# Bias and square sums with small stationary weights on four column parts, rows gathered in three banks and transposed to keys

## The diff under test

The bias weights, with zeros around them, become the stationary operand (128 x 32), and normalised fp32 x moves, 384 columns a matmul. Four duos at a time go to the four 32-wide column parts, at `tile_position=(0, 32 * q)`. The window of `wb_slots` is shifted so that a group of four fills 8 of 32 rows in each part and the other rows add zero; four groups fill one PSUM bank, twelve groups three banks. The square sums go the same way into a fourth bank, with `ones_slots`. ScalarE copies each full bank to `bias_rows`, TensorE transposes it in pieces to keys, and ScalarE and VectorE write `bias` from there. VectorE and ScalarE go over two duos an instruction. The loops of this phase are written out.

```diff
-        x_sq = sb("x_sq", [P, DEEP, 2, N], BF16)
-        x_hi = sb("x_hi", [P, DEEP, 2 * N], F32R)
-        x_lo = sb("x_lo", [P, DEEP, 2 * N], F32R)
+        x_sq = sb("x_sq", [P, 4, 2, UW], BF16)
+        bias_rows = sb("bias_rows", [P, 3, UW])
...
-        BIAS_A, BIAS_B, NORM2, TURN = 0, 3 * BANK, 6 * BANK, 2
-        bias_ps = [[ps[:, c:c + N * 2 * H].rearrange("p (i e h) -> p e h i", e=2, h=H)[:, e, :, :] for e in range(2)]
-                   for c in (BIAS_A, BIAS_B)]
-
-
-        bias_parts = ((1, slice(0, JB), slice(0, JB)), (1, slice(JB, P), slice(0, JB)), (0, slice(0, P), slice(0, P)))
-
-        def bias_tile(n, rows):
-            return bias[rows, :, 2 * n, :]
+        TURN, NORM2_BANK, KEYS_A, KEYS_B = 2, 3, 4, 6
+        norm2_ps = bank[:, NORM2_BANK, 0:UW]
+        assert DUOS == BLOCKS * 4 * DEPTH and 2 * DUOS // 4 <= E
+
+
+        def rows_of_bias(b):
+
+            return bank[:, b, 0:UW]
+
+        def by_query(first, keys):
+
+            return bank[keys, first:first + 2, 0:UW].rearrange("p r (t h) -> p h t r", h=H)
+
+        def bias_tile(u, rows):
+            return bias[rows, :, u, :].rearrange("p h (t r) -> p h t r", r=2)
...
+        def duo_pair(g, half):
+
+            first = 4 * DEPTH * (g // DEPTH) + g % DEPTH + 2 * DEPTH * half
+            return x_all[:, :].rearrange("p (d w) -> p d w", w=2 * PAIR)[:, first:first + DEPTH + 1:DEPTH, :]
...
-            def cut(d, four):
-
-                after(act, p_norm, d + 1)
-                after(act, p_bias, d - 3)
-                pixels = duo(d).rearrange("p (r n) -> p r n", r=2)
-                act.activation(both_rows(x_hi, four), pixels, ACT.Copy).then_inc(p_hi, 1)
-                act.activation(x_sq[:, four, :, :], pixels, ACT.Square).then_inc(p_sq, 1)
-
-            for four in range(DEEP):
-                cut(four, four)
-            with act.Fori(0, DUOS // DEEP - 1) as k:
-                for four in range(DEEP):
-                    cut(DEEP * k + (DEEP + four), four)
-            act.wait_ge(p_bias, DUOS)
-            for n, rows, keys in bias_parts:
-                act.activation(bias_tile(n, rows), bias_ps[n][0][keys, :, :], ACT.Identity,
-                               bias=mask_add[rows, n:n + 1], scale=mask_f[rows, n:n + 1]).then_inc(bias_hi, 1)
+            def rows_out(eng, b):
+
+                eng.wait_ge(p_bias, DEPTH * (b + 1))
+                eng.activation(bias_rows[:, b, :], rows_of_bias(b), ACT.Copy).then_inc(p_rows, 1)
+
+            def squares_of(g, half):
+
+                act.wait_ge(p_norm, 2 * g + half + 1)
+                after(act, p_sums, 2 * g + half - 3)
+                act.activation(x_sq[:, 2 * (g % 2) + half, :, :], duo_pair(g, half), ACT.Square).then_inc(p_sq, 1)
+
+            for g in range(BLOCKS * DEPTH):
+                for half in range(2):
+                    squares_of(g, half)
+                if g % DEPTH == DEPTH - 1 and g > DEPTH:
+                    rows_out(act, g // DEPTH - 1)
+            rows_out(act, BLOCKS - 1)
+            act.wait_ge(keys_mm, 1)
+            for u in range(2):
+                act.activation(bias_tile(u, slice(0, P)), by_query(KEYS_A, slice(0, P)), ACT.Identity,
+                               bias=mask_add[:, 0:1], scale=mask_f[:, 0:1]).then_inc(bias_ok, 1)
...
-            dve.wait_ge(a_hi, 2)
-            dve.tensor_tensor(wb_split[:, :, 1, :], wb_in[:, :, :], wb_split[:, :, 0, :].bitcast(F32), ALU.subtract).then_inc(w_lo, 1)
+            dve.tensor_copy(wb_slots[:, E - 2 * H:E], wb_in[:, :, :].rearrange("p j h -> p (j h)")).then_inc(w_slots, 1)
...
-            def normalise(d):
-                dve.tensor_scalar(duo(d), duo(d), ch_mean[:, 0:1], ch_rstd[:, 0:1], ALU.subtract, ALU.mult).then_inc(p_norm, 1)
-
-            def low(d, four):
-                after(dve, p_hi, d + 1)
-                dve.tensor_tensor(both_rows(x_lo, four), duo(d).rearrange("p (r n) -> p r n", r=2),
-                                  both_rows(x_hi, four).bitcast(F32), ALU.subtract).then_inc(p_lo, 1)
+            def normalise(g, half):
+                pixels = duo_pair(g, half)
+                dve.tensor_scalar(pixels, pixels, ch_mean[:, 0:1], ch_rstd[:, 0:1], ALU.subtract, ALU.mult).then_inc(p_norm, 1)
 
             dve.wait_ge(p_flat, DUOS // 2)
-            normalise(0)
+            normalise(0, 0)
+            normalise(0, 1)
             dve.wait_ge(gram_sb, 4)
             chain(dve.tensor_tensor(gram[:, :, :], gram4[:, :, :], gram4[:, :, :], ALU.mult))
             dve.wait_ge(consts, CONSTS)
             dve.tensor_reduce(squares[0:C, 0:H], gram[:, :, :], AX, ALU.add).then_inc(squares_ok, 1)
-            with dve.Fori(0, DUOS // DEEP - 1) as k:
-                for four in range(DEEP):
-                    normalise(DEEP * k + (four + 1))
-                    low(DEEP * k + four, four)
-            for four in range(DEEP):
-                if four + 1 < DEEP:
-                    normalise(DUOS - DEEP + four + 1)
-                low(DUOS - DEEP + four, four)
-
-
+            for g in range(1, BLOCKS * DEPTH):
+                for half in range(2):
+                    normalise(g, half)
...
-            dve.wait_ge(p_bias, DUOS)
-            dve.tensor_reduce(bound[:, 0:1], ps[:, NORM2:NORM2 + NP * K3], AX, ALU.max).then_inc(bound_part, 1)
-
-            def bias_whole(m):
-                n, rows, keys = bias_parts[m]
-                part = bias_tile(n, rows)
-                dve.wait_ge(bias_hi, 3 if n == 0 else 2)
-                dve.scalar_tensor_tensor(out=part, in0=bias_ps[n][1][keys, :, :], scalar=mask_f[rows, n:n + 1], in1=part,
-                                         op0=ALU.mult, op1=ALU.add).then_inc(bias_ok, 1)
+            dve.wait_ge(p_sums, 2 * BLOCKS * DEPTH)
+            dve.tensor_reduce(bound[:, 0:1], norm2_ps, AX, ALU.max).then_inc(bound_part, 1)
...
-            for m in range(3):
-                bias_whole(m)
-            dve.wait_ge(bias_ok, 3)
-            dve.tensor_copy(bias[:, :, 1, :], bias[:, :, 0, :]).then_inc(bias_ok, 1)
+            dve.wait_ge(keys_mm, 2)
+            for half in range(2):
+                rows = slice(JB * half, JB * (half + 1))
+                dve.tensor_scalar(bias_tile(2, rows), by_query(KEYS_B, slice(0, JB)), mask_f[rows, 1:2], mask_add[rows, 1:2],
+                                  ALU.mult, ALU.add).then_inc(bias_ok, 1)
...
-            pe.wait_ge(w_lo, 1)
+            pe.wait_ge(w_slots, 1)
+            pe.wait_ge(scaled_w, 1)
             pe.wait_ge(p_flat, DUOS // 2)
 
-            def bias_duo(d, four):
-                after(pe, p_lo, d + 1)
-                w = wb_split[:, :, :, :].rearrange("p j e h -> p j (e h)")
+            def bias_group(g):
+                b, slot = divmod(g, DEPTH)
+                w = wb_slots[:, 2 * H * (DEPTH - 1 - slot):2 * H * (DEPTH - 1 - slot) + E]
+                for half in range(2):
+                    pe.wait_ge(p_norm, 2 * g + half + 1)
+                    for q in range(2 * half, 2 * half + 2):
+                        last = pe.matmul(rows_of_bias(b)[E * q:E * (q + 1), :], w,
+                                         duo(4 * DEPTH * b + DEPTH * q + slot),
+                                         start=(slot == 0), stop=(slot == DEPTH - 1), tile_position=(0, E * q))
+                last.then_inc(p_bias, 1)
+
+            def norm2_group(g):
+                groups = BLOCKS * DEPTH
+                for half in range(2):
+                    pe.wait_ge(p_sq, 2 * g + half + 1)
+                    for two in range(2):
+                        q = 2 * half + two
+                        last = pe.matmul(norm2_ps[E * q:E * (q + 1), :], ones_slots[:, E - 2 - 2 * g:2 * E - 2 - 2 * g],
+                                         x_sq[:, 2 * (g % 2) + half, two, :], start=(g == 0), stop=(g == groups - 1),
+                                         tile_position=(0, E * q))
+                    last.then_inc(p_sums, 1)
+
+            def to_keys(b, part):
+                pe.wait_ge(p_rows, b + 1)
+                first, keys = ((KEYS_A, slice(0, P)), (KEYS_B, slice(P, N)))[part]
                 for r in range(2):
-                    for col, keys, rows in ((BIAS_A, slice(0, P), slice(0, P)), (BIAS_B, slice(P, N), slice(0, JB))):
-                        dst = ps[rows, bass.ds(col + 8 * H * d, 8 * H)].rearrange("p (j r w) -> p r j w", j=2, r=2)[:, r, :, :]
-                        for n, part in enumerate((x_hi, x_lo)):
-                            pe.matmul(dst, both_rows(part, four)[:, r, keys], w, start=(n == 0), stop=(n == 1))
-                after(pe, p_sq, d + 1)
-                pixels = x_sq[:, four, :, :].rearrange("p r n -> p (r n)")
-                for k in range(K3):
-                    last = pe.matmul(ps[:, bass.ds(NORM2 + 2 * K3 * d + 2 * k, 2)], pixels[:, k * P:(k + 1) * P], ones_duo[:, :],
-                                     start=True, stop=True)
-                last.then_inc(p_bias, 1)
-
-            with pe.Fori(0, DUOS // DEEP) as k:
```

(48 more changed lines are left out.)

## The program it belongs to

```python
def _L0_conv_ref(pairwise_repr, mask, w_q, w_k, w_v, w_g, b_g, w_b, w_o):
    B, N, D, H, DH = (1, 192, 64, 4, 32)
    x = pairwise_repr
    bias = jnp.einsum('bijd,dh->bhij', x, w_b)
    q = jnp.einsum('brnd,dhe->brhne', x, w_q.reshape(d, h, dh))
    k = jnp.einsum('brnd,dhe->brhne', x, w_k.reshape(d, h, dh))
    v = jnp.einsum('brnd,dhe->brhne', x, w_v.reshape(d, h, dh))
    scores = jnp.einsum('brhie,brhje->brhij', q, k) * scale + bias[:, None]
    scores = jnp.where(mask[:, None, None, None, :], scores, jnp.float32(-1000000000.0))
    attn = jax.nn.softmax(scores, axis=-1)
    o = jnp.einsum('brhij,brhje->brhie', attn, v)
    o = o.transpose(0, 1, 3, 2, 4).reshape(b, n, n, h * dh)
    gates = jax.nn.sigmoid(x @ w_g + b_g)
    return o * gates @ w_o

x = x + _L0_conv_ref(_gn(x), ...)      # x: (1, 192, 192, 64) fp32; _gn: group norm, 32 groups
```

## The kernel as it stood

| what | before |
|---|---|
| median of 3 runs | 740.78 us (740.52 to 741.82) |
| the profiled execution's own time | 740.72 us |
| its span in the profile | 738.9 us |
| busy, share of the span: TensorE, VectorE, ScalarE, GpSimd | 90%, 77%, 70%, 49% |
| TensorE busy from 60 to 125 us | all 65 us |
| VectorE busy, ScalarE busy, from 100 to 105 us | 3.29 us, 3.45 us of 5 |
| granted TensorE clock from 55 to 140 us; from 145 us on | 0.50; 1.00 |

### Its profile

How to read it: one execution, slowest core, us unless ns; L and a number is a source line. 1 busy time by engine, 2 the same in 40 slices (tenths; PEclk the granted TensorE clock), 3 DMA queues, 4 the chain that set the end, 5 groups by cost and what they waited for, 6 DMA issues and landing times.

```text
span 738.9 us, 34417 instructions
## 1 busy us (share of the span) xinstructions
PE 663.5 (90%) x13768; PEld 473.0 (64%) x13768; DVE 571.7 (77%) x1016; ACT 515.0 (70%) x833; POOL 364.6 (49%) x244
## 2 busy tenths in 40 slices
PE   3577998699999999999999999999999999999994
PEld 2457998466666666666666666666666666666663
DVE  2978665388888888888888888888888888888886
ACT  3587665577777777777777777777777777777772
POOL 1331000156555555555555555555555555555563
PEclk9895555699999999999999999999999999999998
DMA  6900000202222222222222222222222222222221
GB/s 187 327 15 21 0 0 0 55 24 67 68 64 64 64 64 64 64 64 64 64 64 64 64 64 64 64 64 64 64 64 64 64 64 64 64 64 64 64 58 47
DMA packets 56738, 47.92 MB, mean 65 GB/s; under 512 B 7104, under 2 KB 56704, under 8 KB 56704
## 3 DMA queue, kind: packets, MB, share of 16 engines
q1 hardware_dynamic: 56704, 47.48, 23.8%
HBM read 19.14 MB, written 9.44 MB: 39 GB/s over the span
## 4 chain that ended last, share of the span: by engine, by line
PE 62%; ACT 13%; DVE 11%; issue 10%; SPq 1%; ACTq 1%; DMA 1%; DVEq 0%; POOL 0%; POOLq 0%
PE ps L876 20%; PE ps L884 11%; PE ps L806 8%; PE ps L841 8%; ACT v_keys L489 7%; PE ps L849 6%; DVE den L684 5%; ACT o_sb L483 5%; PE ps L833 5%; DVE gn_part L558 3%; PE ps L899 2%; SPq L300 1%; PE ps L859 1%; DMA x_all<-in_x 1%; ACTq L246 1%
## 5 line engine op out<-in xcount | busy, mean ns | idle before, releaser
L377 POOL TENSOR_TENSOR prob<-prob,ebias 128x1152 f32<-128x1152 f32 x96 | 254.4, 2650 | 254.7 <-ACT prob L501 254.7
L691 DVE RECIPROCAL rec<-den 128x192 f32<-128x192 f32 x192 | 257.5, 1342 | 0.0
L674 DVE SCALAR_TENSOR_TENSOR prob<-ps,mask_f,bias 128x768 f32<-128x768 f32 x192 | 154.8, 806 | 51.3 <-PE ps L833 48.7
L833 PE MATMUL ps<-qk 32*64 32x192 f32 (+1 forms) x3072 | 146.1, 348 | 6.2 <-issue 4.3
L501 ACT ACTIVATE prob<-ps 128x768 f32<-128x768 f32 x192 | 126.1, 657 | 14.4 <-PE ps L833 11.6
L833 PEld LDWEIGHTS ps<-qk 32*64 32x64 f32 (+1 forms) x3072 | 84.7, 157 | 69.0 <-DVE prob L674 39.1
L483 ACT ACTIVATE o_sb<-ps 128x384 f32<-128x384 f32 x96 | 47.2, 491 | 117.0 <-DVE den L684 117.0
L876 PE MATMUL ps<-prob,v_keys 128*32 128x192 f32 x1536 | 102.6, 330 | 18.2 <-ACT v_keys L489 16.2
L509 ACT ACTIVATE prob<-prob 128x1152 f32<-128x1152 f32 x96 | 113.7, 1184 | 0.4 <-DVE prob L674 0.3
L684 DVE SCALAR_TENSOR_TENSOR den<-e_gate,ps 128x192 f32<-128x192 f32 x192 | 59.4, 351 | 68.7 <-PE ps L884 68.7
L876 PE MATMUL ps<-prob,ones_e 128*32 128x192 f32 x1536 | 102.8, 326 | 0.0
(11 more groups left out here) (113 smaller groups left out, 798.4 us busy)
## 6 DMA issues: line engine op xcount, KB each, us to landing
x_dup<-x_all SPq DMA_DIRECT2D x192, 96.0 KB, 2.1
x_all<-in_x SPq DMA_DIRECT2D x6, 1536.0 KB, 13.3
x_nat<-in_x SPq DMA_DIRECT2D x96, 96.0 KB, 1.9
out<-o_out SPq DMA_DIRECT2D x96, 96.0 KB, 1.6
wv_in<-in_L_conv_w_v SPq DMA_DIRECT2D x2, 32.0 KB, 3.6
wg_in<-in_L_conv_w_g SPq DMA_DIRECT2D x2, 32.0 KB, 2.8
wq_sb<-in_L_conv_w_q SPq DMA_DIRECT2D x1, 32.0 KB, 7.0
wk_sb<-in_L_conv_w_k SPq DMA_DIRECT2D x1, 32.0 KB, 4.7
```

Source lines behind the costliest of these rows:

```text
L377: pool.tensor_tensor(part, part, ebias[:, :, :, :].rearrange("p h u n -> p (h u n)"), ALU.mult).then_inc(p_high, 1)
L674: dve.scalar_tensor_tensor(out=probs_of(par, heads, part), in0=scored(heads, part), scalar=mask_f[:, part:part + 1], in1=table, op0=ALU.mu ...
L691: dve.reciprocal(rec[:, par, r, :], den[:, r, :]).then_inc(rec_ok, 1)
L833: last = pe.matmul(dst, qk[rows, par, 1, r, keys], qk[rows, par, 0, r, :], start=True, stop=True, tile_position=(E * h, at))
```

## Measured

Faster: a run takes 6.7% less time than it did.

| what | before | after |
|---|---|---|
| median | 740.86 us (4 runs) | 691.85 us (4 runs) |
| ratio, 95% interval | | 0.9334 (0.9317 to 0.935) |
| span of the profiled execution | 738.9 us | 690.1 us |
| granted TensorE clock, mean of the span | 0.933 | 0.983 |
| first normalisation starts | 56.40 us | 57.14 us |

The kernel became 49.0 us faster. The profile shows where: the first projection comes 49.6 us earlier, and from there to the end of the span it is 605.8 us, against 605.0 us before. All of the gain lies between the first normalisation and the bound: 70.1 us before, 20.6 us after.

A forecast was written before the change was run, and what follows sets the result against it. VectorE was to bound the pre-loop phase (21.8 + 0.8 us), then 5.9 us of tail; the loop starts near 86.6 instead of 133.9 us, so 740.8 - 47 = 693.8, predicted 694 us, 8 in 10 between 688 and 702.

The forecast's parts named there:

- TensorE stops being the limit: Phase before the main loop: 96 matmuls of 326 ns keep TensorE busy only 6.4 us; twelve groups take about 20 us.
- a row of 0.65 us: Profile row for the main loop's first projection, taken as the high-clock ceiling for one 384-column fp32 pass; 1.67 us low.
- nearly five at a time: Bias matmuls before the main loop: claimed overlap over the four column parts, 96 matmuls of 326 ns in 6.4 us.
- Its way to a slower kernel: Bias matmuls: four column parts do not overlap, a group costs 6.4 us, twelve 77 us, kernel near 748 us; slower 0.03.
- VectorE becomes the limit: Phase before the main loop: 48 normalisations in pairs of about 0.91 us, 21.8 us, plus 0.8 us for Gram work.
- ScalarE following: Phase before the main loop: ScalarE's 24 squarings, under 2 x 506 ns each, follow VectorE closely; last ends near 80.7 us.
- The tail: From the bound's reduction to the main loop's first projection: 7.4 us before, 5.9 us after the change.
- a copy of 0.57 us: Between bound and main loop: a copy said to leave the old 7.4 us, together with one bias write of 1.03 us.
- The loop is unchanged: Main loop: same work as before; its cold first step may win or lose up to 3 us with the clock.

## Afterwards

### Why the prediction was right, and where it was not

The prediction said 694 us (688 to 702); the kernel took 691.85 us. The direction and the place were right, three of its sizes were not, and one cause it did not name.

**Main cause of the outcome.** Before, TensorE loaded every normalised block of x as stationary operand, twice (high and low part), for 16 moving columns a time, at the lower clock: 1.39 us a block, 66.7 us for 48 blocks, all of it on the path. Now x is the moving operand, and at the same clock a block's bias matmuls cost TensorE about a quarter: with matmuls of the new form added to the old kernel, a block's old ones took 0.69 us at the upper clock and one of the new form 0.18 us over four parts (1.29 and 0.34 us at the lower). So TensorE stopped being the limit, and the phase from the first normalisation to the bound fell from 70.1 to 20.6 us. With everything of the change in place but the bias matmuls held to one column part at a time, the kernel took 695.32 us: the overlap of the parts is worth 3.5 us, and 45 of the 49 us come with the swap and what it brings, the higher clock among it. With the high/low split alone dropped and x still stationary, at the lower clock, the kernel took 752.14 us, slower than before: that alone was not the cause. But it is part of the gain: with the split VectorE needs 0.39 us for a normalisation and 0.47 us for `x_lo`, by estimate 41 us for 48 blocks, whatever TensorE does. No run had the swap with the split kept.

**A part of that is the clock, which the prediction did not name.** It priced the old phase at the level it was seen at, 0.50 (1.2 GHz), which is right for the sum, but it did not say that the new one would run at the upper level, 1.00 (2.4 GHz), from about 62 us on. With matmuls of the new form added to the old phase, the clock came up and the eight old bias matmuls of a block fell from 1.29 to 0.69 us. By estimate, the old phase at the upper clock would have taken TensorE at most 0.69 + 0.16 us a block (bias and square sums), VectorE 0.86 us, about 41 us in all. So about 25 us of the old 67 us were due to the low clock, and about 20 us of the gain would be left with both phases at the upper clock. The change brings both shares, and the runs separate them only by that estimate. Ahead of the phase TensorE had waited 4.5 us before and 3.2 us after for its first operands, and the clock was down in both (0.50 from 60 to 62 us); what differed is whether it came up again. With two 384-column bf16 streams onto two output columns added to each old block it did not, with eight 384-column fp32 streams onto 32 it did.

The Trainium skill, "TensorE: Matmul & The Clock Gate", section "What's actually happening", says that a gate passes half or all of the clock pulses, by how busy TensorE has lately been. The two levels agree with the trace. The busy time of the profile does not tell which of them is granted: it was 5.00 of 5 us at 0.50 before, and 4.09 of 5 us at 1.00 after (70 to 75 us).

**TensorE stops being the limit: right, with a cost read wrongly.** The prediction took a row of 0.65 us as one 384-column fp32 matmul at the upper clock. It was two, and one costs 0.32 us. It also read "nearly five at a time" from records whose mean holds their latency; eight records that would need 1.6 us in series took 0.98 us, of which 0.49 us is the last one's own: about two at a time for this form. Its way to a slower kernel, four parts in series at 748 us, rested on the doubled price and on the lower clock: with the bias matmuls held to one part, at the upper clock for most of the phase, the kernel took 695.32 us.

**VectorE becomes the limit: the step that failed.** The prediction put two blocks at 0.91 us on VectorE and 24 of them at 21.8 us, with ScalarE following. Measured was 0.60 us a pair on VectorE and 0.75 us on ScalarE, so ScalarE is the limit. VectorE's 0.91 us doubled a latency of 475 ns. From one start to the next a block of 384 columns takes 0.39 us (the first normalisation of before and the instruction behind it, 56.40 and 56.79 us), and 768 columns take 0.60 us: 0.21 us for 384 more columns. With half of ScalarE's squarings, and TensorE's sums of them, left out the bound came 2.7 us earlier. TensorE waited for the squares, 0.39 us before a pair of sums, so it is ScalarE that ends the phase. From the first normalisation to the bound it was 20.6 us, where the prediction had 24.3.

The Trainium skill, "VectorE: DVE Perf Modes", section "Mode 2×_2P — use both read ports for one tensor", says that an fp32 instruction with one tensor in SBUF and a scalar handles two elements a cycle, and one with two tensors one. The trace agrees in direction: 0.21 us for 384 further elements is 0.55 ns an element, where `x_lo`, with two tensors, takes 0.47 us from start to start for 384, or 1.2 ns an element with its fixed cost in it.

**The tail: 5.9 us predicted, 6.6 us measured.** It struck a copy of 0.57 us, which was never on TensorE's path. Before, TensorE waited for the three bias writes and set off 1.03 us after the last of them, while the copy ran beside. After, it again sets off 1.03 us after the last write (83.28 to 84.31 us). The rest is a reduction over 384 columns instead of 288, 0.57 us against 0.47, and bias writes of 1.09 us each.

**The loop is unchanged: right.** It was 605.0 us from the first projection before and 605.8 us after. The first projection takes 1.67 us in both, at the lower clock. Before, the clock had been at 0.50 all through the phase and the tail. After, it was 1.00 from 75 to 80 us, TensorE had no matmul from 80 us to the projection at 84.31 us, and it was 0.50 from there for 5 us.

The errors compensate only a little. The phase was 3.7 us shorter than said, the tail 0.7 us longer, and the start 0.7 us later, which leaves the 2.3 us by which the loop began earlier than predicted.

### What to carry to other kernels

When a small matrix meets a large one, let the large one move: with x stationary a block's bias matmuls, of 16 moving columns each, took 0.69 us at the upper clock, with x moving 0.32 us on one column part and 0.18 us over four. Before costing a stage from rows, count what one row holds (an fp32 matmul is two records here), and take the pace from busy time over count or from start to start, never from the mean latency. Read the granted clock of the stage too: a TensorE that is listed as busy all the time can be at half its clock, and another form of matmul may bring it back.

### What the runs showed of the hardware that was not expected

- VectorE's back-to-back fp32 normalisations (one tensor, in SBUF) held up GpSimd's sum over partitions: 14.65 us, against 1.96 us with VectorE made to wait. Before, it took 2.08 us beside one `x_lo`, of two tensors, and parts of two normalisations; that `x_lo` took 1.25 us, where the mean of `x_lo` from 90 to 180 us is 0.56 us. The Trainium skill, "SBUF — State Buffer", section "Who interferes with whom", says that VectorE in its two-port modes and GpSimd exclude each other from a shared pair of ports. The trace agrees in so far as VectorE's normalisations held the sum up; no run shows that it is the ports. It was not on the path after the change, and became the last to end when half of the squarings were gone.
- fp32 x as the stationary operand, in half as many matmuls, cost TensorE more than two rounded halves: 1.59 us against 1.29 us a block, both at a granted clock of 0.50.
- A TensorE busy without a gap stayed at a granted clock of 0.50 for 65 us before, and for 100 us with bf16 streams added; with fp32 streams of 32 output columns added it was 0.50 up to 64 us, 0.85 from 64 to 66 us and 1.00 from there on.
